# Preloading four token tiles and reordering the first stage of an attention and LoRA layer on eight cores

## The chip, the cores and the metric

One Trainium2 chip, all 8 cores, no traffic between them. The time is device microseconds of the slowest core; the profile and its trace show core 6, which was the slowest in the profiled execution.

## What is computed

One pre-norm layer on x of shape (4, 2048, 4096), float32 in and out. Cut to what matters:

```python
def attn(x):                       # x is layernormed; 8 KV heads of 128, 4 query groups
    q, k, v = x @ wq, x @ wk, x @ wv
    scores = softmax(einsum('bghqd,bhdk->bhqk', q, k) / sqrt(128))   # sums over the groups g
    values = einsum('bhqk,bhkd->bhqd', scores, v)
    return values @ wo
def ffn(x):                        # x is layernormed; A_eff, B_eff: gate's mix of 16 LoRAs
    return x @ kernel + bias + (x @ A_eff.T) @ B_eff.T + (x @ A_shared.T) @ B_shared.T
x = x + attn(layernorm(x))
x = x + ffn(layernorm(x))
```

Since the scores sum over the 4 query groups, the kernel sums the 4 slices of wq first and computes one Q for each KV head.

## The kernel before

Each core has one half of a sequence, 1024 "own" tokens (x_own), and needs K and V of the other half too (x_oth, 1024 tokens). Tokens come in 16 tiles of 128 (t = 0 to 7 other, 8 to 15 own). The program has no scheduler: each engine's list is written by hand, with semaphores between them.

**Stage 1, K and V of the other half.** For each tile t, SP loads it (2 MB, `xb<-x_oth` or `xb<-x_own`) into one of two buffers `xb`; tile t waits until tile t-2 is normalised (`a_norm`). VectorE takes its statistics (`bn1`, 8 instructions), ScalarE the square root and the normalised bf16 tile `xtm` (one buffer; `sqrt_norm`, which waits until TensorE has transposed the tile before), TensorE transposes it in four groups of eight 128x128 blocks into PSUM `psS` (`ln_t`), VectorE copies groups 0 and 1 and ScalarE groups 2 and 3 into the chunk `xc` (`evac_lt1`), which holds four tiles. xc0 has tiles 0 to 3, xc1 4 to 7, xc2 8 to 11, xc3 12 to 15; xc3 lies where xc0 was, so tiles 12 to 15 can be copied out only after group 29. Against the chunks TensorE multiplies 16 weight slices (K and V of 8 heads, loaded by POOL as float32 and cast to bf16 on the way into `ring`, 4 slots) in 32 groups `gi` of 32 matmuls (`proj_oth`): slices 0 to 3 on xc0 (groups 0 to 3), then on xc1 (groups 4 to 7), then slice by slice, and slices 14 and 15 on xc0 (28, 29) before xc1 (30, 31). The table `T_AFTER` says after which group a tile is transposed:

```python
T_AFTER = {0: 4, 1: 5, 2: 6, 3: 7, 9: 8, 11: 9, 13: 10, 15: 11}
```

Tiles 12 to 15 are transposed around the halves of groups 30 and 31.

**Stage 2, the heads.** For each of 8 heads six own groups (K, V, Q for own chunks xc2 and xc3; groups 32 to 37 are head 0's, in the order `FIRST_HEAD`) are cut into quarters of 8 matmuls, three to a step g, and laid between scores, softmax, transposes of P and P times V of the tiles of 128 queries. Q's weight slice comes as four loads in two halves, the last three accumulating (`add_wq`): each waits for the one before it on POOL. Every load of POOL's stands in one in-order list: K of head 0, Q parts 0 and 1, V of head 0, Q parts 2 and 3, K of head 1, and so on; V of head 0 waits for group 30 to free its slot. At steps 8 to 39 VectorE mixes LoRA's A and then B out of 32 tiles `lraw` (loaded by SP); the mixed A goes to HBM (`s_tmpa`).

**Stage 3, wo and the second layernorm**, then **stage 4, the big kernel** in 64 blocks of 128x512, of which the first four are computed while the last tile is normalised. Then 64 matmuls apply A (`psS<-xn2c,A_cat`, L837), four B (L820). A_cat is loaded here: `A_cat<-s_tmpa` by SP and `A_cat<-last` (the shared A, cast) by POOL, both in pieces of 32 numbers; B_cat's two halves right behind them on the same queues. ScalarE's list has a load of `res` for tile 7 (it waits for the store `s_xnew` of tile 7) ahead of its copy of A's product to `Ax_bf`.

## Time and profile before

| what | value |
| --- | --- |
| time, median of 3 runs | 1477.36 us (1476.84 to 1478.05) |
| profiled execution | 1481.19 us |
| its span on core 6 | 1479.6 us |
| spans of the 8 cores in it | 1466.4 to 1479.6 us |
| TensorE busy on core 6 | 1382.7 us (93%) |
| HBM read, written by core 6 | 305.70 MB, 34.08 MB |

The profiled execution took 1.6 us more than its slowest core's span, which is launch and end. TensorE is busy nearly all the time, so what a change can take away is what stands in its idle time and in matmuls run at a low clock; the idle time lies in the first 120 us, around 312 to 340 us, and at 1008 us.

### The profile page before, as it was taken

The page shows a single profiled execution, that of the slowest core. Times are in us where ns is not written, and L with a number is a line of the kernel's source. Part 1 is how long each engine was busy: PE and PEld are TensorE (multiplying, and loading weights), DVE is VectorE, ACT ScalarE, POOL GpSimd, SP SyncE. Part 2 cuts the span into 40 slices and gives each one's busy share as a digit, 9 for nine tenths or more (in the row PEclk, how much of TensorE's full clock was granted, in tenths as well). Part 3 has the DMA queues.
Part 4 walks back from the last instruction along what each step waited for, and adds up shares of the span by engine and source line. Part 5 has one row for each costly group of instructions (what it writes and reads, how often), then busy time and mean ns, then how long its engine had stood idle before and what let it go on. Part 6 is the DMA issues. An engine that isn't in the chain of part 4 may idle for free.

```text
span 1479.6 us, 20625 instructions; the slowest of 8 cores (1466.4 to 1479.6 us)
## 1 busy us (share of the span) xinstructions
PE 1382.7 (93%) x7936; PEld 701.2 (47%) x7936; DVE 606.0 (41%) x866; ACT 369.5 (25%) x385; POOL 93.3 (6%) x142
## 2 busy tenths in 40 slices
PE   1198999988999999999999999997999999999999
PEld 1144554444455555555555555553444444444443
DVE  3553241020566767765555696730311111111111
ACT  3352341142333333333333346450000000000000
POOL 0000000011110111101110000010000000000000
PEclk9599999998999999999999999998999999999999
DMA  8867674479998998979974547799977376485410
GB/s 212 213 201 182 145 193 113 80 146 152 143 177 157 180 165 160 179 135 144 144 118 70 143 171 232 295 193 219 191 193 159 106 177 135 122 186 117 117 57 36
DMA packets 56366, 231.54 MB, mean 156 GB/s; under 512 B 13840, under 2 KB 13840, under 8 KB 42768
## 3 DMA queue, kind: packets, MB, share of 16 engines
q0 software_dynamic: 23744, 109.59, 47.5%
q1 hardware_dynamic: 23312, 103.86, 20.4%
q10 hardware_dynamic: 9216, 16.78, 4.1%
q8 instruction: 67, 1.10, 0.3%
q14 instruction: 27, 0.22, 0.1%
HBM read 305.70 MB, written 34.08 MB: 230 GB/s over the span
## 4 chain that ended last, share of the span: by engine, by line
PE 84%; DMA 8%; DVE 4%; ACT 2%; issue 1%; DVEq 0%; SPq 0%; ACTq 0%; POOLq 0%
PE psP L645 35%; PE psS L814 15%; PE psP L814 7%; PE psP L787 5%; PE psT L730 4%; PE psS L717 4%; DMA xb<-x_oth 3%; PE psO L742 3%; PE psO L814 3%; PE psT L814 3%; DMA A_cat<-last 3%; DVE stats L486 2%; PE psS L639 2%; ACT xtm L304 2%; PE psS L837 1%
## 5 line engine op out<-in xcount | busy, mean ns | idle before, releaser
L645 PE MATMUL psP<-xc,ring 128*128 128x512 bf16 x2560 | 588.9, 381 | 17.8 <-DVE xc L495 17.8
L645 PEld LDWEIGHTS psP<-xc,ring 128*128 128x128 bf16 x2560 | 245.6, 98 | 290.1 <-issue 23.2
L814 PE MATMUL psS<-kerb,xn2c 128*128 128x512 bf16 x1024 | 226.6, 379 | 0.0
L516 DVE TENSOR_REDUCE asm<-psS 128x1 f32<-128x2048 f32 x64 | 146.5, 2289 | 102.8 <-PE psS L717 102.7
L386 ACT ACTIVATE P<-psS,asm 128x2048 bf16<-128x2048 f32 x64 | 125.9, 1967 | 170.3 <-DVE asm L516 148.9
L814 PEld LDWEIGHTS psS<-kerb,xn2c 128*128 128x128 bf16 x1024 | 97.6, 98 | 120.8 <-issue 7.5
L522 DVE COPY PT<-psT 128x1024 bf16<-128x1024 bf16 x128 | 88.3, 690 | 87.6 <-PE psT L730 87.5
L787 PE MATMUL psP<-wos,O_fm 128*128 128x512 bf16 x512 | 114.4, 379 | 0.3 <-DVE xr L566 0.3
L814 PE MATMUL psP<-kerb,xn2c 128*128 128x512 bf16 x512 | 113.6, 379 | 0.0
L486 DVE BATCH_NORM_STATS2 stats<-xb 128x6 f32<-128x512 f32 x128 | 77.5, 679 | 67.8 <-DMA xb<-x_oth 48.7
L622 DVE TENSOR_TENSOR res<-res,psS 128x512 f32<-128x512 f32 x32 | 22.0, 688 | 182.6 <-PE psS L820 182.6
L639 PE MATMUL psS<-idn,xtm 128*128 128x128 bf16 x512 | 40.8, 252 | 58.7 <-ACT xtm L304 58.3
L730 PEld LDWEIGHTS psT<-idn,P 128*128 128x128 bf16 x1024 | 67.2, 98 | 32.4 <-issue 5.8
L730 PE MATMUL psT<-idn,P 128*128 128x128 bf16 x1024 | 78.0, 219 | 3.1 <-DVE PT L522 3.1
L814 PEld LDWEIGHTS psP<-kerb,xn2c 128*128 128x128 bf16 x512 | 48.9, 98 | 59.8 <-issue 3.2
L787 PEld LDWEIGHTS psP<-wos,O_fm 128*128 128x128 bf16 x512 | 49.3, 98 | 56.7 <-issue 1.2
L614 DVE TENSOR_TENSOR res<-res,bias_sb 128x512 f32<-128x512 f32 x64 | 43.7, 684 | 64.7 <-DMA bias_sb<-bias_b 59.6
L639 PEld LDWEIGHTS psS<-idn,xtm 128*128 128x128 bf16 x512 | 38.2, 116 | 62.3 <-issue 61.1
L304 ACT ACTIVATE xtm<-xb,stats 128x4096 bf16<-128x4096 f32 x16 | 60.8, 3800 | 18.3 <-DVE stats L479 12.9
L880 POOL DMA_DIRECT2D ring<-wq x48 | 42.7, 896 | 253.8 <-DMA ring<-wq 248.6
L814 PE MATMUL psO<-kerb,xn2c 128*128 128x512 bf16 x256 | 57.1, 379 | 0.0
L814 PE MATMUL psT<-kerb,xn2c 128*128 128x512 bf16 x256 | 57.1, 379 | 0.0
(80 smaller groups left out, 872.6 us busy)
## 6 DMA issues: line engine op xcount, KB each, us to landing
ring<-wq POOLq DMA_DIRECT2D x64, 512.0 KB, 9.1
kerb<-ker POOLq DMA_DIRECT2D x32, 1024.0 KB, 20.1
xb<-x_oth SPq DMA_DIRECT2D x8, 2048.0 KB, 11.7
ring<-wk POOLq DMA_DIRECT2D x16, 1024.0 KB, 11.2
ring<-wv POOLq DMA_DIRECT2D x16, 1024.0 KB, 12.4
xb<-x_own SPq DMA_DIRECT2D x8, 2048.0 KB, 9.3
xr<-x_own SPq DMA_DIRECT2D x8, 2048.0 KB, 10.1
s_xnew<-xr SPq DMA_DIRECT2D x8, 2048.0 KB, 9.5
```

Of the source, the lines that this page charges most:

```text
L304: e.activation(dst, src, AF.Identity, scale=st(t, 4), bias=st(t, 5)).then_inc(a_norm, 1)
L386: e.activation(P[n % 2][:, :], psS[:, :], AF.Exp, bias=nmx[n % 2], accum_out=sexp[n % 2]).then_inc(a_exp, 1)
L486: op = e.bn_stats(st(t, 16 + 6 * k, 6), xb[t % 2][:, k * 512:(k + 1) * 512])
L516: e.tensor_reduce(nmx[n % 2], psS[:, :], AX.X, ALU.max, negate=True).then_inc(v_max, 1)
L522: e.tensor_copy(PT3[:, half * 8:(half + 1) * 8, (m % 2) * 128:(m % 2 + 1) * 128], psT3).then_inc(v_pt, 1)
L639: op = e.transpose(psL[:, g * 1024 + k * 128:g * 1024 + (k + 1) * 128], src[:, kc * 128:(kc + 1) * 128], idn[:, :])
L645: op = e.matmul(psP[gid % 2], w[:, kc * 128:(kc + 1) * 128], x[:, kc * CH:(kc + 1) * CH], start=(kc == 0), stop=(kc == NKC - 1))
L717: op = e.matmul(psS[:, c * 512:(c + 1) * 512], q, kk[:, (c % 2) * CH:(c % 2 + 1) * CH], start=True, stop=True)
L730: op = e.transpose(psTb[:, k * 128:(k + 1) * 128], P[m % 2][:, blk * 128:(blk + 1) * 128], idn[:, :])
L742: op = e.matmul(psO[:, 0:256], v[:, (blk % 8) * 128:(blk % 8 + 1) * 128], PT3[:, blk, :], start=(blk == 0), stop=(blk == 15))
L787: op = e.matmul(psP[w % 2], O_fm[:, hh * TOWN + qt * 128:hh * TOWN + (qt + 1) * 128], wos[cb][:, hh * 512:(hh + 1) * 512], start=(hh == 0) ...
L814: op = e.matmul(cbank[t], xt[:, kc * CH + (t % 4) * 128:kc * CH + (t % 4 + 1) * 128], kerb[j % 9][:, k * 512:(k + 1) * 512], start=(kc == ...
```

## The change

- Four buffers `xb` for tiles 0 to 7 (the two new ones lie in the place of xc2, which is free until tile 8 is copied out); tiles 0 to 3 are issued at once. Tiles 4 and 5 wait for weight slices 0 and 1 to land, 6 and 7 for tiles 4 and 5, tile 8 for tile 7; slice 0 (and 1 behind it) waits for tile 3, slice 2 for tile 4, slice 3 for tile 5.
- Two buffers `xtm` up to tile 11, one from tile 12.
- `T_AFTER`, and the lists of ScalarE and VectorE with it: tile 4 is transposed after group 1, 5 after 2, 6 and 7 after 3; tiles 12, 13, 14 after groups 29, 30, 31, and tile 15 in step g = 1 of head 0. VectorE copies tiles 3 to 7 out before the statistics of the next tile, and tiles 0 to 2 after them.
- Head 0's own groups: K, V and Q on xc2 first, then on xc3.
- A_cat has a place of its own; VectorE writes the mixed A into it directly and casts the shared A from a 33rd `lraw` tile. The scratch `s_tmpa`, both A_cat loads and their semaphores go.

```diff
--- before.py
+++ after.py
@@ -23,7 +23,7 @@
 KiB = 1024
 
 
-FIRST_HEAD = [("K", 0), ("V", 0), ("K", 1), ("Q", 0), ("V", 1), ("Q", 1)]
+FIRST_HEAD = [("K", 0), ("V", 0), ("Q", 0), ("K", 1), ("V", 1), ("Q", 1)]
 OTHER_HEADS = [("K", 0), ("K", 1), ("Q", 0), ("V", 0), ("V", 1), ("Q", 1)]
 
 LAG = 5
@@ -50,7 +50,7 @@
 
 OTH = sorted(((sl, c) for sl in range(16) for c in range(2)), key=lambda a: oth_group(*a))
 V_OTH = [gi for gi, (sl, c) in enumerate(OTH) if sl % 2]
-T_AFTER = {0: 4, 1: 5, 2: 6, 3: 7, 9: 8, 11: 9, 13: 10, 15: 11}
+T_AFTER = {1: (4,), 2: (5,), 3: (6, 7), 9: (8,), 11: (9,), 13: (10,), 15: (11,), 29: (12,), 30: (13,), 31: (14,)}
 
 LN2T_AFTER = {4: 0, 5: 1, 7: 2, 9: 3, 11: 4, 13: 5, 15: 6}
 
...
@@ -118,9 +117,10 @@
     lraw = [sb("lraw0", [128, 1024], F32, 50), sb("lraw1", [128, 1024], F32, 54)]
     lacc = sb("lacc", [128, 1024], F32, 58)
     lout = sb("lout", [128, 1024], BF16, 62)
-
-    xb = [sb("xb0", [128, D], F32, 96), sb("xb1", [128, D], F32, 112)]
-    xtm = sb("xtm", [128, D], BF16, 128)
+    A_cat = sb("A_cat", [128, 2 * 1024], BF16, 203.5)
+
+    xb = [sb(f"xb{i}", [128, D], F32, off) for i, off in enumerate((96, 112, 64, 80))]
+    xtm = [sb("xtm0", [128, D], BF16, 128), sb("xtm1", [128, D], BF16, 192)]
     P = [sb("P0", [128, 2048], BF16, 96), sb("P1", [128, 2048], BF16, 100)]
     PT = sb("PT", [128, 16 * 256], BF16, 104)
     O_fm = sb("O_fm", [128, NH * TOWN], BF16, 112)
...
@@ -159,6 +158,20 @@
     psT3 = psTb.rearrange("p (b q) -> p b q", q=128)
     A3 = A_cat.rearrange("p (kc r) -> p kc r", r=64)
 
+    def x_buf(t):
+        return t % 4 if t < 8 else t % 2
+
+    def x_loads(t):
+        return t // 4 + 1 if t < 8 else (t - 8) // 2 + 3
+
+    def xtm_buf(t):
+
+        return xtm[t % 2 if t < 12 else 0]
+
+    def xtm_before(t):
+
+        return t - 2 if t <= 12 else t - 1
+
     def st(t, i, n=1):
         o = 64 * (t % 2)
         return stats[:, o + i:o + i + n]
...
@@ -231,22 +243,27 @@
         def sync_prog(e):
             e.dma_start(out=idn[:, :], in_=ident).then_inc(d_idn, 16)
             e.dma_start(out=gate_b[:, :], in_=gate_bi).then_inc(d_gate, 16)
+
             for t in range(16):
                 src = x_oth if t < 8 else x_own
-                if t >= 2:
-                    e.wait_ge(a_norm, t - 1)
-                e.dma_start(out=xb[t % 2][:, :], in_=src[(t % 8) * 128:(t % 8 + 1) * 128, :]).then_inc(d_x[t % 2], 16)
+                if t >= 4:
+                    e.wait_ge(a_norm, t - 3 if t < 10 else t - 1)
+                if t in (4, 5):
+                    e.wait_ge(d_ring[t - 4], 16)
+                if t in (6, 7):
+                    e.wait_ge(d_x[t - 6], 32)
+                if t == 8:
+                    e.wait_ge(d_x[3], 32)
+                e.dma_start(out=xb[x_buf(t)][:, :], in_=src[(t % 8) * 128:(t % 8 + 1) * 128, :]).then_inc(d_x[x_buf(t)], 16)
 
             e.wait_ge(t_grp, 32)
-            for k in range(32):
+            for k in range(33):
                 if k >= 2:
                     e.wait_ge(v_lora, k - 1)
-                e.dma_start(out=lraw[k % 2][:, :], in_=(lat if k < 16 else lbt)[k % 16]).then_inc(d_lraw[k % 2], 16)
-                if k == 17:
-                    e.wait_ge(v_lout, 1)
-                    e.dma_start(out=s_tmpa, in_=lout[:, :]).then_inc(d_tmp[0], 16)
+                src = lat[k] if k < 16 else lbt[k - 16] if k < 32 else last
+                e.dma_start(out=lraw[k % 2][:, :], in_=src).then_inc(d_lraw[k % 2], 16)
             e.wait_ge(v_lout, 2)
-            e.dma_start(out=s_tmpb.rearrange("r (a c) -> (r a) c", a=4), in_=lout[:, :]).then_inc(d_tmp[1], 16)
+            e.dma_start(out=s_tmpb.rearrange("r (a c) -> (r a) c", a=4), in_=lout[:, :]).then_inc(d_tmp, 16)
 
             def load_xr(qt):
                 e.dma_start(out=xr[qt][:, :], in_=x_own[qt * 128:(qt + 1) * 128, :]).then_inc(d_xr[qt], 16)
@@ -277,9 +294,7 @@
             store_xnew(6)
             e.wait_ge(a_norm, 23)
             e.wait_ge(d_xnew[6], 16)
-            e.wait_ge(d_tmp[0], 16)
-            e.dma_start(out=A3[:, :, 0:32], in_=s_tmpa.rearrange("p (kc r) -> p kc r", r=32)).then_inc(d_acat[0], 16)
-            e.wait_ge(d_tmp[1], 16)
+            e.wait_ge(d_tmp, 16)
             e.dma_start(out=B_cat[0:32, :], in_=s_tmpb).then_inc(d_bcat[0], 16)
             store_xnew(7)
             e.wait_ge(a_norm, 24)
@@ -299,12 +314,12 @@
                 e.wait_ge(v_ln[t % 2], 5 * (t // 2) + 3)
                 e.activation(st(t, 3), st(t, 2), AF.Sqrt).then_inc(a_sqrt, 1)
                 e.wait_ge(v_ln[t % 2], 5 * (t // 2) + 5)
-                if t >= 1:
-                    e.wait_ge(t_lt, 4 * t)
+                if 2 <= t < 16:
+                    e.wait_ge(t_lt, 4 * xtm_before(t) + 4)
                 e.activation(dst, src, AF.Identity, scale=st(t, 4), bias=st(t, 5)).then_inc(a_norm, 1)
 
             def norm1(t):
-                sqrt_norm(t, xb[t % 2][:, :], xtm[:, :])
+                sqrt_norm(t, xb[x_buf(t)][:, :], xtm_buf(t)[:, :])
 
             def evac_lt1(t):
                 for g in (2, 3):
@@ -333,29 +348,36 @@
 
             norm1(0)
             norm1(1)
-            evac_lt1(0)
-            norm1(2)
-            evac_lt1(1)
-            norm1(3)
+            for t in (0, 1):
+                evac_lt1(t)
+                norm1(t + 2)
             evac_lt1(2)
             evac_lt1(3)
-            norm1(4)
-            for gi in range(31):
+            for gi in range(32):
+                if gi in (2, 3):
+                    norm1(gi + 3)
                 evac_oth(gi)
                 if gi >= 1 and gi - 1 in V_OTH:
                     evac_vt_oth(gi - 1)
-                if gi in T_AFTER:
-                    evac_lt1(T_AFTER[gi])
-                    norm1(T_AFTER[gi] + 1)
-                if gi == 29:
-                    norm1(13)
-                    evac_lt1(12)
-                    norm1(14)
-                    evac_lt1(13)
-            norm1(15)
-            evac_lt1(14)
-            evac_lt1(15)
-            evac_oth(31)
+                if gi == 0:
+                    norm1(4)
+                elif gi in (1, 2):
+                    evac_lt1(gi + 3)
+                elif gi == 3:
+                    evac_lt1(6)
+                    norm1(7)
+                    evac_lt1(7)
+                    norm1(8)
+                elif gi == 6:
+                    norm1(9)
+                elif gi in (9, 11, 13):
+                    evac_lt1(T_AFTER[gi][0])
+                    norm1(T_AFTER[gi][0] + 2)
+                elif gi == 15:
+                    evac_lt1(11)
+                elif gi in (29, 30, 31):
+                    norm1(gi - 16)
+                    evac_lt1(gi - 17)
 
             def evac_own(gid):
                 h, j = divmod(gid - 32, 6)
@@ -393,6 +415,8 @@
                     evac_vt_oth(31)
                 if r in (1, 5):
                     evac_own(32 + 6 * h + (0 if r == 1 else 3))
+                if g == 1:
+                    evac_lt1(15)
                 if n >= 3 and n % 2 == 1:
                     evac_o((n - 3) // 2)
                 if r in (2, 6):
@@ -479,11 +503,11 @@
                 e.tensor_scalar(st(t, 5), st(t, 0), st(t, 4), -1.0, ALU.mult, ALU.mult).then_inc(v_ln[t % 2], 1)
 
             def bn1(t):
-                e.wait_ge(d_x[t % 2], 16 * (t // 2 + 1))
+                e.wait_ge(d_x[x_buf(t)], 16 * x_loads(t))
                 if t >= 2:
                     e.wait_ge(a_norm, t - 1)
                 for k in range(8):
-                    op = e.bn_stats(st(t, 16 + 6 * k, 6), xb[t % 2][:, k * 512:(k + 1) * 512])
+                    op = e.bn_stats(st(t, 16 + 6 * k, 6), xb[x_buf(t)][:, k * 512:(k + 1) * 512])
                 op.then_inc(v_ln[t % 2], 1)
                 ln_aggr(t)
 
@@ -496,19 +520,20 @@
 
             bn1(0)
             ln_scale(0)
-            for t in range(1, 13):
-                bn1(t)
-                evac_lt1(t - 1)
+            for t in range(1, 16):
+                if 4 <= t <= 8:
+                    evac_lt1(t - 1)
+                if 10 <= t <= 13:
+                    evac_lt1(t - 2)
+                if t != 14:
+                    bn1(t)
+                if t == 13:
+                    bn1(14)
                 ln_scale(t)
-            bn1(13)
-            bn1(14)
-            ln_scale(13)
-            evac_lt1(12)
-            ln_scale(14)
-            evac_lt1(13)
-            bn1(15)
-            evac_lt1(14)
-            ln_scale(15)
+                if t <= 3:
+                    evac_lt1(t - 1)
+                if t >= 13:
+                    evac_lt1(t - 1)
             evac_lt1(15)
 
             def max_s(n):
@@ -542,9 +567,10 @@
                                            ALU.mult, ALU.add).then_inc(v_lora, 1)
                 if n == 15:
                     e.wait_ge(v_lora, k + 1)
-                    if k == 31:
-                        e.wait_ge(d_tmp[0], 16)
-                    e.tensor_copy(lout[:, :], lacc[:, :]).then_inc(v_lout, 1)
+                    if k == 15:
+                        e.tensor_copy(A3[:, :, 0:32], lacc.rearrange("p (kc r) -> p kc r", r=32)).then_inc(v_lout, 1)
+                    else:
+                        e.tensor_copy(lout[:, :], lacc[:, :]).then_inc(v_lout, 1)
 
             for g in range(64):
                 n = g - LAG
@@ -558,6 +584,9 @@
                     scale_p(n)
                 if 8 <= g < 40:
                     lora(g - 8)
+                if g == 40:
+                    e.wait_ge(d_lraw[0], 16 * 17)
+                    e.tensor_copy(A3[:, :, 32:64], lraw[0].rearrange("p (kc r) -> p kc r", r=32)).then_inc(v_lout, 1)
 
             def add_wo(w):
                 qt, cb = divmod(w, 8)
@@ -669,22 +698,13 @@
 
             e.wait_ge(d_idn, 16)
             for t in range(4):
-                ln_t(t, xtm)
-            for gi in range(30):
+                ln_t(t, xtm_buf(t))
+            for gi in range(32):
                 proj_oth(gi, range(32))
                 if gi >= 1 and gi - 1 in V_OTH:
                     vt_oth(gi - 1)
-                if gi in T_AFTER:
-                    ln_t(T_AFTER[gi], xtm)
-            ln_t(12, xtm)
-            proj_oth(30, range(16))
-            ln_t(13, xtm)
-            proj_oth(30, range(16, 32))
-            vt_oth(29)
-            ln_t(14, xtm)
-            proj_oth(31, range(16))
-            ln_t(15, xtm)
-            proj_oth(31, range(16, 32))
+                for t in T_AFTER.get(gi, ()):
+                    ln_t(t, xtm_buf(t))
 
             def proj_own(h, j):
 
@@ -705,7 +725,7 @@
 
             def scores(n):
                 h, i = divmod(n, 8)
-                e.wait_ge(a_grp, own_group(h, "Q", i // 4) + 1)
+                e.wait_ge(a_grp, max(own_group(h, "Q", i // 4), own_group(h, "K", 1)) + 1)
                 if n == 0:
                     e.wait_ge(v_lt, 32)
                     e.wait_ge(a_lt, 32)
@@ -760,6 +780,8 @@
                 proj_own(h, 3 * r)
                 if g == 0:
                     vt_oth(31)
+                if g == 1:
+                    ln_t(15, xtm_buf(15))
                 if n >= 3 and n % 2 == 1:
                     pv((n - 3) // 2, g // 8)
                 if n >= 0:
@@ -829,8 +851,7 @@
                     ker_quarter(0, t, q)
                 if q == 1:
                     ln_t(23, x2tm)
-            e.wait_ge(d_acat[0], 16)
-            e.wait_ge(d_acat[1], 16)
+            e.wait_ge(v_lout, 3)
             e.wait_ge(a_lt, 64)
             for c in range(2):
                 for kc in range(NKC):
@@ -881,9 +902,9 @@
 
             for n in range(16):
                 if n == 0:
-                    e.wait_ge(d_x[1], 16)
-                if n == 1:
-                    e.wait_ge(d_x[1], 32)
+                    e.wait_ge(d_x[3], 16)
+                if n in (2, 3):
+                    e.wait_ge(d_x[n - 2], 32)
                 load_slice(n, (wv if n % 2 else wk)[n // 2])
             load_slice(slice_of(0, "K"), wk[0])
             add_wq(0, 0)
@@ -925,7 +946,6 @@
                 if j == 3:
                     e.wait_ge(a_norm, 23)
                     e.wait_ge(d_xnew[6], 16)
-                    e.dma_start(out=A3[:, :, 32:64], in_=last.rearrange("p (kc r) -> p kc r", r=32)).then_inc(d_acat[1], 16)
                     e.dma_start(out=B_cat[32:64, :], in_=lbst).then_inc(d_bcat[1], 16)
 
         with nc.Block() as block:
```

In the order of the instructions, TensorE from group 28 to the first scores. In names, the digit after a name is the buffer, and the number behind the underscore is the program's; `psS<-idn,xtm` is a tile's 32 transposes, `psT` or `psO<-idn,vf` those of a V group. Before:

```order
L645 MATMUL psP1<-xc0_43,ring3_68 128x512 x32
L639 MATMUL psS<-idn_86,xtm_60 128x128 x32
L645 MATMUL psP0<-xc1_44,ring2_67 128x512 x16
L639 MATMUL psS<-idn_86,xtm_60 128x128 x32
L645 MATMUL psP0<-xc1_44,ring2_67 128x512 x16
L667 MATMUL psT<-idn_86,vf0_90 128x128 x4
L639 MATMUL psS<-idn_86,xtm_60 128x128 x32
L645 MATMUL psP1<-xc1_44,ring3_68 128x512 x16
L639 MATMUL psS<-idn_86,xtm_60 128x128 x32
L645 MATMUL psP1<-xc1_44,ring3_68 128x512 x16
L645 MATMUL psP0<-xc2_45,ring0_65 128x512 x8
```

The changed program at the same place:

```order
L674 MATMUL psP1<-xc0_43,ring3_72 128x512 x32
L668 MATMUL psS<-idn_90,xtm0_63 128x128 x32
L674 MATMUL psP0<-xc1_44,ring2_71 128x512 x32
L696 MATMUL psT<-idn_90,vf0_94 128x128 x4
L668 MATMUL psS<-idn_90,xtm0_63 128x128 x32
L674 MATMUL psP1<-xc1_44,ring3_72 128x512 x32
L668 MATMUL psS<-idn_90,xtm0_63 128x128 x32
L674 MATMUL psP0<-xc2_45,ring0_69 128x512 x8
L696 MATMUL psO<-idn_90,vf1_95 128x128 x4
L674 MATMUL psP0<-xc2_45,ring0_69 128x512 x24
L668 MATMUL psS<-idn_90,xtm0_63 128x128 x32
L674 MATMUL psP1<-xc2_45,ring2_71 128x512 x32
```

Between two tiles' transposes there is now a whole group instead of half of one, and the fourth tile's stand four quarters into head 0.

VectorE around tiles 6 and 7 of the changed program (BN_STATS are a tile's statistics, COPY xc1 is half of a tile being copied out; before, each tile's statistics stood ahead of the copy of the tile before it):

```order
L510 BN_STATS stats_92<-xb2_61 128x6 x8
L494 BN_AGGR stats_92<-stats_92 128x2
L496 TENSOR_SCALAR stats_92<-stats_92 128x1
L501 RECIPROCAL stats_92<-stats_92 128x1
L503 TENSOR_SCALAR stats_92<-stats_92 128x1
L519 COPY xc1_44<-psS 128x8x128 x2
L510 BN_STATS stats_92<-xb3_62 128x6 x8
```

The copy of tile 6 now stands between the statistics of tiles 6 and 7.

## Rows read from the trace of the kernel before

**Rows 1.** Who waited for whom on TensorE, core 6: us in total, times, longest

```profile
PE psS L639 <- ACT xtm L304: 58.3, 8, 24.7
PE psP L645 <- DVE xc L495: 17.8, 2, 14.9
PE psS L837 <- DMA A_cat<-last: 10.6, 1, 10.6
```

**Rows 2.** Timeline of TensorE, 0 to 135 us: start, us, line, tiles, count

```profile
75.09 8.79 PE L645 MATMUL psP<-xc,ring 128*128 128x512 bf16 x32 [14.90 <-DVE xc L495]
...
85.51 7.07 PE L645 MATMUL psP<-xc,ring 128*128 128x512 bf16 x32
92.42 1.95 PE L639 MATMUL psS<-idn,xtm 128*128 128x128 bf16 x32
94.20 7.07 PE L645 MATMUL psP<-xc,ring 128*128 128x512 bf16 x32
...
119.29 8.75 PE L645 MATMUL psP<-xc,ring 128*128 128x512 bf16 x32 [2.90 <-DVE xc L495]
```

**Rows 3.** Timeline of VectorE, 0 to 135 us

```profile
12.91 4.84 DVE L486 BATCH_NORM_STATS2 stats<-xb 128x6 f32<-128x512 f32 x8 [12.91 <-DMA xb<-x_oth]
...
101.48 4.85 DVE L486 BATCH_NORM_STATS2 stats<-xb 128x6 f32<-128x512 f32 x8 [4.86 <-DMA xb<-x_oth]
...
107.02 1.29 DVE L495 COPY xc<-psS 128x1024 bf16<-128x1024 bf16 x2
```

**Rows 4.** Timeline of ScalarE, 0 to 135 us

```profile
108.84 3.80 ACT L304 ACTIVATE xtm<-xb,stats 128x4096 bf16<-128x4096 f32 x1 [1.49 <-DVE stats L479]
```

**Rows 5.** Timeline of POOL, 0 to 420 us: its loads by time of issue

```profile
19.47 0.67 POOL L862 DMA_DIRECT2D ring<-wk  x1 [18.77 <-DMA xb<-x_oth]
...
323.02 0.55 POOL L862 DMA_DIRECT2D ring<-wv  x1 [14.92 <-PE psP L645]
...
351.11 0.53 POOL L878 DMA_DIRECT2D ring<-wq  x1 [3.87 <-DMA ring<-wq]
```

**Rows 6.** DMA issues at 44.5 to 60 us: KB each, us to landing

```profile
ring<-wv POOLq DMA_DIRECT2D x1, 1024.0 KB, 34.9
...
xb<-x_oth SPq DMA_DIRECT2D x1, 2048.0 KB, 19.1
```

**Rows 7.** DMA issues at 316 to 317 us

```profile
xb<-x_own SPq DMA_DIRECT2D x1, 2048.0 KB, 9.0
```

**Rows 8.** Tiles xb (first row) and ring at 280 to 400 us: landing times, min, median, max

```profile
DMA to landing us min/median/max: 8.8/10.2/23.3
...
DMA to landing us min/median/max: 7.2/9.1/18.7
```

**Rows 9.** Timeline of TensorE, 290 to 350 us

```profile
310.60 1.95 PE L639 MATMUL psS<-idn,xtm 128*128 128x128 bf16 x32
...
337.11 3.57 PE L639 MATMUL psS<-idn,xtm 128*128 128x128 bf16 x32 [8.16 <-ACT xtm L304]
```

**Rows 10.** Timeline of ScalarE, 280 to 400 us: the copy of a finished V group

```profile
358.76 0.60 ACT L374 ACTIVATE vf<-psP 128x512 bf16<-128x512 f32 x1 [6.37 <-PE psP L645]
```

**Rows 11.** Spans of the cores and their mean granted TensorE clock

```profile
core 6: 1479.6 us, clock 0.973
core 7: 1468.1 us, clock 0.978
```

**Rows 12.** Timeline of TensorE at A_cat: core 6, then core 7

```profile
1019.05 16.47 PE L837 MATMUL psS<-xn2c,A_cat 128*64 128x512 bf16 x64 [10.64 <-DMA A_cat<-last]
...
1006.53 14.00 PE L837 MATMUL psS<-xn2c,A_cat 128*64 128x512 bf16 x64
1022.20 0.59 PE L820 MATMUL psP<-B_cat,Ax_bf 64*128 64x512 bf16 x2 [1.67 <-ACT Ax_bf L462]
```

**Rows 13.** Windows of core 6: PE, PEld, DVE, ACT, POOL busy, PEclk, DMA share, GB/s

```profile
1008.00:1019.00 11.00, 0.41 (x2) 0.00 (x0) 0.00 (x0) 0.00 (x0) 0.00 (x0) 0.61 1.06 248
```

**Rows 14.** Groups by line on core 6: LoRA's cast on VectorE

```profile
L547 DVE CAST lout<-lacc x2: 693/694/694, 522.2 to 648.1; 128x1024 bf16<-128x1024 f32 x2
```

More of the change, by code:

```diff
@@ L103, in build_nc @@
     s_xnew = nc.dram_tensor("s_xnew", [TOWN, D], F32, kind="Internal").ap()
-    s_tmpa = nc.dram_tensor("s_tmpa", [128, 1024], BF16, kind="Internal").ap()
     s_tmpb = nc.dram_tensor("s_tmpb", [32, D], BF16, kind="Internal").ap()
@@ L143, in build_nc @@
     kerb = [sb(f"kerb{i}", [128, D], BF16, off) for i, off in enumerate((192, 168, 176, 184, 50, 136, 128, 144, 160))]
-    A_cat = sb("A_cat", [128, 2 * 1024], BF16, 96)
     B_cat = sb("B_cat", [64, D], BF16, 100)
@@ L183, in build_nc @@
         d_gate = sem("d_gate")
-        d_x = [sem("d_x0"), sem("d_x1")]
+        d_x = [sem(f"d_x{i}") for i in range(4)]
         d_ring = [sem(f"d_ring{i}") for i in range(5)]
@@ L187, in build_nc @@
         d_lraw = [sem("d_lraw0"), sem("d_lraw1")]
-        d_tmp = [sem("d_tmpa"), sem("d_tmpb")]
+        d_tmp = sem("d_tmp")
         d_wos = [sem(f"d_wos{i}") for i in range(8)]
@@ L192, in build_nc @@
         d_ker = [sem(f"d_ker{i}") for i in range(9)]
-        d_acat = [sem("d_acat0"), sem("d_acat1")]
         d_bcat = [sem("d_bcat0"), sem("d_bcat1")]
```

## Prediction

> **What bounds the kernel now.** I read the waits of TensorE first, since the page has it 93% busy: of its idle time 58.3 us wait for normalised x tiles, 17.8 for chunks copied out, 10.6 for A_cat [rows 1]. The timelines place them. In stage 1 the first projection starts at 75.09 and the fifth, which needs tiles 4 to 7, at 119.29 [rows 2]; from there TensorE runs through to the transposes of tile 12 at 310.60, which I call T. Then tile 15 comes late (8.16 us of idle before 337.11, [rows 9]), and the group after the next two ends such that head 0's third own group starts at 358.7 (the copy of the second starts at 358.76, [rows 10]), T+48.1. Last, A_cat: 10.64 us, and the 64 matmuls behind it take 16.47 us where core 7, which hardly waited, needs 14.00 [rows 12]; over the idle 11 us the granted clock averages 0.61 of full speed, so most of it was at the lower level, 1.2 GHz [rows 13], and the first of those matmuls ran at it too. Everything after is TensorE at full speed. So three stretches decide, and the rest moves along with them.
>
> **Reads in stage 1.** Tiles 0 and 1, issued together, land at 12.91 and 19.47 [rows 3, 5]: in order, 6.6 us apart. Three weight slices and two x tiles, each 2 MB to read, are in flight from 44.7 us; the last slice took 34.9 us [rows 6], so 79.6 - 44.7 = 34.9 for five, 6.75 each after some 1.2 of latency. I take 6.6 for x alone, 6.75 in a mixture. Before, the queue runs dry whenever SP waits for a tile to be normalised, and the seventh tile's successor lands only at 101.48 [rows 3].
>
> **Changed stage 1, step by step.** Tiles 0 to 3 land at 12.9, 19.5, 26, 33. Statistics, root, normalising: a tile's normalising starts 108.84 - 101.48 = 7.4 us after it lands, 1.3 of it the copy between [rows 3, 4], so 6.1, and takes 3.8 [rows 4]. The first projection then starts near 51 instead of 75, as VectorE no longer takes tile 4's statistics first. That alone gives nothing: the fifth projection ends the stage, and it needs tile 7. The eight reads left (slices 0 to 3, tiles 4 to 7) start at 33 + 2.3 (an estimate: tile 0, issued at 2 and landed at 12.9, has 4.3 us beside its 6.6, and I give half of that to a gap between two transfers of which the second waits for the first) = 35.3. Tile 7 is last, at 35.3 + 8 x 6.75 = 89.3, tile 6 at 82.6. Now VectorE's new order bites: tile 7's statistics stand behind tile 6's copy. Tile 6: normalised from 88.7 to 92.5, two groups of eight transposes at the low clock 1.8 (half of 3.57, [rows 9]), a copy of 0.7: 95.0. Tile 7: normalised 101.1 to 104.9. From there to the fifth projection it is as before, 119.29 - 112.64 = 6.65 [rows 2, 4]: **111.6, a gain of 7.7 us**. The four projections and four tiles' transposes before it take 8.8 + 3 x 6.9 + 4 x 1.8 = 36.7 from 51 [rows 2], 88, so they are not the bound; the second xtm buffer is worth nothing beyond this. Bounds: nothing, if the waits between loads cost what the reads win; 37 us, if reads took only 4.5 us (see the first rival) and TensorE's own 36.7 from 45 became the end.
>
> The Trainium skill (HBM Reference, Specifications) gives some 358 GB/s per core with both cores of a domain reading; by it a tile would take 5.9 us (estimate) and the fifth projection would start some 10 us earlier still. The trace's 6.6 us is 318 GB/s, measured with all cores reading, and the sum goes by that.
>
> **T to head 0's third group.** A group lasts 6.9 us, a tile's transposes 1.8 [rows 2], a V group's 0.2. Changed order: tile 12, group 30, tile 13, group 31, tile 14: 1.8 + 6.9 + 0.2 + 1.8 + 6.9 + 1.8 = T+19.4, then four quarters and V's transposes, T+26.5. Tiles 13 and 14 have a whole group to be normalised (3.8) and copied: no wait. Tile 15's load still waits for tile 13 to be normalised, T+5.9, issue T+6.1. It took 9.0 us before, with little beside it [rows 7], 19.1 beside weight slices [rows 6]; as V of head 0 is now issued at T+8.9 (group 30's end) instead of T+12.4 [rows 5], I take 13: T+19. Normalised T+25.2 to 29.0 (ScalarE then still copies tile 14, 1.9, before the last transposes), transposes end near T+32. Two quarters of step 1 and two of step 2 later the third group could start: T+38.9.
>
> That third group is now Q, not K. Q's last part had landed when POOL went on at 351.11, 28.1 us after V's issue at 323.02 [rows 5], some 27.6 without POOL's own delay; Q was the fourth group then and had until 358.7 + 6.9 = 365.6. Now V is issued at T+8.9, and more stands beside it: some 4 us more of tile 15, and two lraw loads of 0.5 MB, released by group 31 at T+17.9, some 1.7 each. T+8.9 + 27.6 + 5.8 = T+42.3. So **TensorE waits about 3.4 us for Q, and the third group starts at T+42.3 instead of T+48.1: a gain of 5.8 us**. Ends: if everything lands early, T+35.2 (12.9 gained); if both remaining rounds of Q take the longest landing there, 18.7 us [rows 8], T+47.3 (0.8 gained). K and V of head 1 are issued behind Q, into slots that free with groups 31 and 35, and are needed seven steps later. Scores 0 waits for K instead of Q to be copied, the same 1 us.
>
> **A_cat.** Core 6 loses the wait of 10.64 and 16.47 - 14.00 = 2.47 us [rows 12]: 1466.5. Another core then ends last: core 7 (1468.1, [rows 11]) had no such wait, but 1.67 us for Ax_bf, whose copy stands on ScalarE behind a load that waits for the store of the last xnew, and that store stood on SP behind A_cat's pieces; it goes too: 1466.4. So the slowest is at 1466.5, whichever it is. Two bf16 casts and a third of 0.69 us [rows 14] lie on VectorE in step 40, where LoRA's own work has ended: nothing; were it exposed, 0.7. The 33rd lraw load of 1.7 us of DMA time: nothing. B_cat's pieces are 8 KB or whole rows and no longer queue behind A_cat.
>
> **Sum.** Against the profiled execution: 1481.19 - 1479.6 = 1.6 around the span; 1466.5 + 1.6 - 7.7 - 5.8 = 1454.6. The median of the runs is 3.8 us under that execution, which I put down to shorter waits for A_cat; these go, so nothing is taken off for it. Forecast 1455 us, 22 under the median.
>
> **Rivals.**
> - *Faster reads.* Four tiles queued leave no gaps. The shortest landing, 8.8 us [rows 8], less tile 0's fixed 4.3 is 4.5 us a tile; half-way to 6.75 is 5.6, and eleven reads ahead of tile 6 save 12 us: 1443. By the figure of the Trainium skill's page above it would be 1445 (estimate). Against it, the five queued reads of rows 6 went at 6.75. 0.07.
> - *Stage 1 gains nothing.* Each tile from 4 on costs a serial 6.1 + 3.8 + 2.5 once VectorE's copy stands first; if x4 and x5 are also held up by the ring loads that they must wait for, the fifth projection stays at 119: 1462. 0.10.
> - *Late tile 15 and Q*, by the upper bound above: 1460. 0.15.
> - *A_cat's wait is passed on* to B_cat (landing 40 us after issue was seen only with A_cat ahead) or to ker slices 4 to 7: up to 13 us back, 1468. 0.09.
> - *The four x loads don't land in order* but together near 33: the change then doesn't bring the first tile early. Statistics start at 33, a tile each 7.7 us, first projection 73, 36.7 of work: 110. No loss: 1455. 0.03.
> - *Slower.* Head 0's Q sits in TensorE's list ahead of everything. It costs whatever Q lands after T+38.9. It decides against the change once Q lands some 26 us later than I say, T+68. The two remaining rounds would have to take the 34.9 us of the deepest queue [rows 6] each: T+9.9 + 69.8 = T+79.7, 37 us more, 1492. Before, V and both rounds together took 28.1. 0.02.
>
> My forecast itself has 0.54. **Range** 1446 to 1468: the case of faster reads and the slower one lie outside (0.09), with some of the tails. Differences under 0.2% (3 us) can't be told from none here. Faster by more: every case but the last, 0.96; within: 0.02; slower: 0.02.
>
> **What the next profile would show.** First projection near 51 us, fifth near 112; before the fifth, VectorE's statistics of tile 7 start when tile 6 is copied, not when tile 7 lands. Waits for xtm 50 to 70 us, most of it now before the fifth projection. Tile 15's transposes wait 1 to 4 us; the third own group waits for `ring<-wq` about 3 us. No wait at L837's successor, all cores within a few us of each other. Wrong would be: fifth projection before 105 or after 117, a wait for Q over 8 us, any wait at A_cat's or B_cat's matmuls, or new waits for `ring` between group 5 and 27.

## The result and the profile after

The changed kernel takes 1462.12 us (median; 1459.82 to 1508.05), the kernel before in the same session 1477.39. The ratio is 0.989 (95% interval 0.9872 to 0.9907): 16 us less, 1.1%. In some executions of any kernel some cores run TensorE at a lower granted clock than the others, as in the one of 1508.05; they are left out of the times and ratios below, and such cores of a trace out of the readings, but for the two ratios that are called too high. The other four executions are at 1459.82 to 1464.15, their median is 1460.3. The profiled execution took 1464.15 us; its slowest core was core 4.

Spans of the cores in the changed kernel, where those of before were 1466.4 to 1479.6:

```profile
core 0: 1457.3 us, clock 0.986
core 1: 1451.6 us, clock 0.992
...
core 4: 1462.6 us, clock 0.983
```

The waits of TensorE on core 4, as in [rows 1]:

```profile
PE psS L668 <- ACT xtm L319: 50.7, 7, 24.7
PE psP L674 <- DMA ring<-wk: 8.0, 1, 8.0
PE psP L674 <- DMA ring<-wq: 5.2, 1, 5.2
```

The wait for `A_cat` is gone and that for `xc` nearly so. Two weight slices, neither waited for before, now stop the engine: slice 2 of stage 1 and the last part of head 0's Q. (On four other cores slice 3 does too, for 0.6 to 1.5 us.) TensorE's timeline in stage 1, core 4, against [rows 2]:

```profile
51.21 15.94 PE L674 MATMUL psP<-xc,ring 128*128 128x512 bf16 x64 [1.32 <-ACT xc L329]
67.08 1.95 PE L668 MATMUL psS<-idn,xtm 128*128 128x128 bf16 x32
77.03 9.77 PE L674 MATMUL psP<-xc,ring 128*128 128x512 bf16 x32 [8.00 <-DMA ring<-wk]
...
86.85 1.95 PE L668 MATMUL psS<-idn,xtm 128*128 128x128 bf16 x32
89.02 7.07 PE L674 MATMUL psP<-xc,ring 128*128 128x512 bf16 x32 [0.22 <-DVE xc L519]
99.43 3.46 PE L668 MATMUL psS<-idn,xtm 128*128 128x128 bf16 x32 [3.34 <-ACT xtm L319]
112.54 3.57 PE L668 MATMUL psS<-idn,xtm 128*128 128x128 bf16 x32 [9.65 <-ACT xtm L319]
117.54 7.07 PE L674 MATMUL psP<-xc,ring 128*128 128x512 bf16 x32 [1.43 <-ACT xc L329]
```

The first projection starts 24 us earlier, the fifth less than 2. VectorE, same core, between them (the whole timeline's statistics and copies from tile 5 on):

```profile
67.79 1.29 DVE L519 COPY xc<-psS 128x1024 bf16<-128x1024 bf16 x2 [4.92 <-PE psS L668]
69.00 4.83 DVE L510 BATCH_NORM_STATS2 stats<-xb 128x6 f32<-128x512 f32 x8
...
87.57 1.29 DVE L519 COPY xc<-psS 128x1024 bf16<-128x1024 bf16 x2 [12.12 <-PE psS L668]
88.78 4.83 DVE L510 BATCH_NORM_STATS2 stats<-xb 128x6 f32<-128x512 f32 x8
...
101.89 4.83 DVE L510 BATCH_NORM_STATS2 stats<-xb 128x6 f32<-128x512 f32 x8
```

Read this as a chain. Statistics of tile 5 start at 69.00. Its transposes stand on TensorE behind the projection with slice 2, which waits 8.00 us; so the copy of tile 5 comes at 87.57, and only then the statistics of tile 6, though tile 6 had landed at 80.5 (issued at about 56.3, 24.2 us). Tile 7 had landed by 89.6 (22.0 us from its issue) and its statistics start at 101.89. Slice 2 itself took 20 us, in this view of the DMA issues at 55.9 to 57.5 us:

```profile
xb<-x_oth SPq DMA_DIRECT2D x1, 2048.0 KB, 24.2
ring<-wk POOLq DMA_DIRECT2D x1, 1024.0 KB, 19.8
```

The second stretch, TensorE from tile 12's transposes (T = 307.16) to the first scores on core 4, against [rows 9]:

```profile
307.16 1.95 PE L668 MATMUL psS<-idn,xtm 128*128 128x128 bf16 x32
...
335.40 1.50 PE L668 MATMUL psS<-idn,xtm 128*128 128x128 bf16 x24 [1.54 <-ACT xtm L319]
...
337.58 7.07 PE L674 MATMUL psP<-xc,ring 128*128 128x512 bf16 x32
349.89 16.77 PE L674 MATMUL psP<-xc,ring 128*128 128x512 bf16 x64 [5.25 <-DMA ring<-wq]
367.72 0.59 PE L737 MATMUL psS<-koth,qown 128*128 128x512 bf16 x2 [1.06 <-ACT kown L389]
```

Tile 15 is 1.54 us late instead of 8.16, and the third own group starts at T+42.7 instead of T+48.1. But it starts after 5.25 us of idle, and the 64 matmuls from there take 16.77 us where 64 at full speed take 13.97 (a row of the run with one xtm buffer, shown in the last section). The granted clock of that stretch is the third number from the end:

```profile
349.89:366.66 16.77, 16.77 (x64) 6.86 (x64) 0.00 (x0) 0.60 (x1) 2.29 (x3) 0.83 0.81 118
```

0.83 is the mean over a first part at the lower level, 1.2 GHz (0.50 from 350 to 355 us), and the rest at 2.4 GHz (1.00 from 356 us). The Trainium skill (TensorE: Matmul & The Clock Gate, What's actually happening) says that an idle TensorE drops to the 1.2 GHz level; the row agrees.

Last, `A_cat` on the same core, against [rows 12]:

```profile
997.39 3.61 PE L836 MATMUL psP<-kerb,xn2c 128*128 128x512 bf16 x16 [1.41 <-DMA kerb<-ker]
...
1004.38 14.00 PE L858 MATMUL psS<-xn2c,A_cat 128*64 128x512 bf16 x64
```

Because the slowest core is another one than before, the comparison by stretches is made over all eight cores, from the same rows of each core's timeline. "Fifth" is the start of the fifth projection; "T to scores" goes to the first `psS<-koth,qown`; "scores to A" ends at the first matmul with `A_cat`.

| mean of the 8 cores, us | before | after |
| --- | --- | --- |
| first projection | 73.9 | 51.1 |
| fifth projection | 117.1 (114.2 to 119.3) | 114.7 (112.1 to 117.5) |
| fifth to T | 191.7 | 189.7 |
| T to scores | 62.7 (62.2 to 63.1) | 59.2 (57.2 to 60.7) |
| scores to A | 640.1 (634.4 to 645.5) | 634.9 (634.4 to 636.7) |
| A to the end | 460.6 | 458.1 |

How far another execution would move these means is seen from two runs below that leave stage 1 as in the changed kernel: their fifth projection starts at 114.5 (V of head 0 behind Q's third part) and 116.3 (old order of head 0's groups) on the mean. So the 2.3 us gained in stage 1 could as well be 0.8 to 2.6.

Core 6 alone went from 1479.6 to 1457.5: 4.6 in stage 1, 1.9 to T, 2.6 to the scores, 10.5 to the matmuls with `A_cat` and 2.4 from there on, together the 22.1. Core 4 was the fastest before (1466.4) and gains 3.8 only; in stage 1 it lost 3.3.

### The profile page after: what moved, and what is told of

Read it like the earlier page. It is cut to its first block, busy times and chain, and to the rows that moved or that the text cites. A ratio compares the mean times of both kernels' runs of the same rounds, so it can differ in the third digit from the quotient of the medians.

```text
span 1462.6 us, 20625 instructions; the slowest of 8 cores (1451.6 to 1462.6 us)
## 1 busy us (share of the span) xinstructions
PE 1384.0 (95%) x7936; PEld 700.8 (48%) x7936; DVE 606.0 (41%) x867; ACT 369.8 (25%) x385; POOL 90.4 (6%) x141
## 4 chain that ended last, share of the span: by engine, by line
PE 85%; DMA 10%; DVE 2%; issue 1%; ACT 1%; SPq 0%; POOL 0%; DVEq 0%; ACTq 0%; POOLq 0%
PE psP L674 35%; PE psS L836 15%; PE psP L836 7%; PE psP L809 5%; PE psT L750 4%; PE psS L737 4%; PE psO L762 3%; PE psO L836 3%; PE psT L836 3%; DMA xb<-x_oth 3%; DMA kerb<-ker 2%; DMA ring<-wq 2%; DMA ring<-wk 2%; PE psS L668 2%; PE psS L858 1%
```

## The experiments

Each ratio is to the kernel before, run in turns with it on one chip. The chip is not the same for all of them (1477.39 to 1479.74 us for the kernel before), so runs are compared by their ratios. My theory of the stage 1 loss: copy out of tile t-1, statistics, normalising and transposing of tile t form one serial chain, and slice 2's wait pushes it once more. The first three runs take these apart.

**VectorE's statistics of tiles 5 to 8 ahead of the copies.**

```diff
-                if 4 <= t <= 8:
+                if t == 4:
                     evac_lt1(t - 1)
...
                     bn1(14)
+                if 5 <= t <= 8:
+                    evac_lt1(t - 1)
                 ln_scale(t)
```

> The changed kernel, but VectorE takes the statistics of tiles 5 to 8 ahead of the copy of the tile before (tile 4's stay behind tile 3's copy). Theory (a serial chain copy, statistics, normalise, transpose of 13.1 us a tile sets tiles 6 and 7): the fifth projection starts near 109 us on core 4 instead of 117.5, 6 to 8 us earlier on every core, and the time falls to about 1455. Rival (the last x tile's landing at 89.6 sets it): the fifth projection stays within 1 us, 1462.

Runs at 1453.26 to 1459.47 us, ratio 0.9855 (0.9839 to 0.9872). The fifth projection starts at 105.9 to 111.8 on the eight cores, mean 108.1 instead of 114.7. VectorE on its slowest core, core 7:

```profile
78.56 4.85 DVE L510 BATCH_NORM_STATS2 stats<-xb 128x6 f32<-128x512 f32 x8 [5.25 <-DMA xb<-x_oth]
86.08 1.29 DVE L519 COPY xc<-psS 128x1024 bf16<-128x1024 bf16 x2 [1.94 <-PE psS L670]
89.70 4.85 DVE L510 BATCH_NORM_STATS2 stats<-xb 128x6 f32<-128x512 f32 x8
```

Tile 6's statistics now start as it lands, at 78.56, although TensorE still waits 6.06 us for slice 2. Of the 6.7 us that the fifth projection gains on the mean, the time gains 4 to 5; 0.7 goes between it and T (190.4 on the mean). "On every core" was too much: the gain is 7.4 to 10.6 on six cores, 2.7 and 0.5 on the other two.

**Slice 2 issued early, alone.**

```diff
-                if n in (2, 3):
-                    e.wait_ge(d_x[n - 2], 32)
+                if n == 3:
+                    e.wait_ge(d_x[0], 32)
```

> The changed kernel, but weight slice 2 is issued right behind slices 0 and 1 and no longer waits for tile 4. Theory (the 8.0 us wait of the third group for slice 2 is handed on by the chain to tiles 5, 6 and 7): that wait goes, tile 5 is transposed near 76 to 80 us instead of 86.9, and the fifth projection starts 4 to 6 us earlier, about 1457. Rival (the total of reads is what counts): tile 5 lands later by what slice 2 takes, and the fifth projection stays within 1.5 us.

1461.89, 1462.06 and 1463.79 us, against 1477.8 for the kernel before: 0.989 to 0.991. The ratio, 0.9953 (0.9908 to 0.9998), is too high. No gain: slice 2's wait is gone, but slices and x share the reads, so tile 4 landed at 61.80 instead of 56.41 (core 4), and the chain starts from there:

```profile
61.80 4.84 DVE L510 BATCH_NORM_STATS2 stats<-xb 128x6 f32<-128x512 f32 x8 [12.60 <-DMA xb<-x_oth]
...
75.04 4.83 DVE L510 BATCH_NORM_STATS2 stats<-xb 128x6 f32<-128x512 f32 x8
...
88.01 4.83 DVE L510 BATCH_NORM_STATS2 stats<-xb 128x6 f32<-128x512 f32 x8
...
101.24 4.83 DVE L510 BATCH_NORM_STATS2 stats<-xb 128x6 f32<-128x512 f32 x8
```

13.1 us a tile (39.44 over three steps), and the fifth projection at 116.89, where the changed kernel has 117.54. So with the new order on VectorE a delay ahead of tile 5's transposes is carried to the end of the stage, and slice 2's wait and a later tile 4 are two such delays of about the same size. Not tried: tile 5's transposes ahead of the projection with slice 2, as in the kernel before.

**Both.**

> Statistics first and slice 2 issued early together. Theory (with VectorE's order mended the fifth projection is held by slice 2's wait, 6.3 us, and then by the last tile's landing near 89.5 plus 16): it starts near 105 us instead of 107 to 112, time about 1455. Rival (slice 2 in front makes tile 4 land 5.4 us later, near 61.8, and the chain of tiles 4 to 7 hands that on): no earlier than with statistics first alone, 1457 to 1459.

1454.87 to 1457.21 us, ratio 0.9843 (0.9827 to 0.9859), the same as the statistics alone; the fifth projection starts at 107.1 on the mean against 108.1.

**The LoRA part alone,** on the kernel before: `A_cat` in its own place, mixed and cast there by VectorE, both loads and the scratch gone; the diff is the change's own for these lines, of which this is the end that TensorE sees.

```diff
-            e.wait_ge(d_acat[0], 16)
-            e.wait_ge(d_acat[1], 16)
+            e.wait_ge(v_lout, 3)
```

> The kernel before with only the LoRA part of the change: A_cat at its own place, written by VectorE, no loads of it in stage 4. Theory (the wait for A_cat and the low clock behind it are worth up to 13 us on the slowest core, and nothing else changes): no wait at L837's matmuls, 14.0 us for them, first scores to A_cat's matmuls 634.4 us on every core, all cores near 1466, time 1468. Rival (the DMA time is only passed on to B_cat or ker): a new wait of 4 to 10 us there and a time above 1472.

1467.31 to 1469.42 us, ratio 0.994 (0.9927 to 0.9952): 8.9 us. The spans are 1462.5 to 1465.8. Core 6 of it:

```profile
997.34 3.61 PE L812 MATMUL psP<-kerb,xn2c 128*128 128x512 bf16 x16 [1.07 <-DMA kerb<-ker]
...
1004.34 14.00 PE L834 MATMUL psS<-xn2c,A_cat 128*64 128x512 bf16 x64
```

Nearly all of the wait is gone for good; some 1 us comes back as a wait for a `ker` slice (scores to A 634.7 to 635.9 over the cores).

**V of head 0 behind Q's third part on POOL,** against the wait for Q.

```diff
             add_wq(0, 1)
-            load_slice(slice_of(0, "V"), wv[0])
             add_wq(0, 2)
+            load_slice(slice_of(0, "V"), wv[0])
             add_wq(0, 3)
```

> The changed kernel, but POOL issues head 0's V behind part 2 of Q instead of ahead of it, so that part 2 doesn't wait for group 30 to free V's slot. Theory (the third own group waits for Q since its last two rounds start only then): the wait for ring<-wq of 4 to 5.5 us goes to under 1, tile 12's transposes to the first scores takes about 55.5 us instead of 57.2 to 60.7, time about 1457.5. Rival (the queue's total is full there and V is then late): a wait for ring<-wv of the same size takes its place, 1462.

1460.01 to 1462.05 us; the ratio, 0.9886 (0.9869 to 0.9903), is that of the change, so the theory's 1457.5 was missed. The wait for Q is gone, but Q's third part now travels beside tile 15. Core 4:

```profile
336.98 2.79 PE L668 MATMUL psS<-idn,xtm 128*128 128x128 bf16 x32 [3.47 <-ACT xtm L319]
339.56 21.74 PE L674 MATMUL psP<-xc,ring 128*128 128x512 bf16 x96
362.36 0.59 PE L737 MATMUL psS<-koth,qown 128*128 128x512 bf16 x2 [1.05 <-ACT kown L389]
```

Here T is 306.82, so the scores start at T+55.5; on the other cores up to T+59.5. Part of the gain went back into waits for `ker` (scores to A 635.2 to 637.8).

**The same with the statistics first.**

> Statistics first, and V of head 0 issued behind part 2 of Q. Theory (the two mends lie in different stretches and add up): fifth projection at 107 to 112 us, tile 12's transposes to first scores 55.5 to 58.5 us, time about 1454 (1457.6 less 3 to 4). Rival (what is won is given back at the third stage's waits for ker slices): 1457.

1455.07 to 1458.31 us, ratio 0.9846 (0.9832 to 0.986), where the statistics alone gave 0.9855: the two can't be told apart. T to scores is 0.8 us shorter on the mean (57.8 against 58.6), and scores to A 1.7 longer (636.3 against 634.6), as the rival has it.

**Head 0's groups in the order of before,** everything else as changed.

```diff
-FIRST_HEAD = [("K", 0), ("V", 0), ("Q", 0), ("K", 1), ("V", 1), ("Q", 1)]
+FIRST_HEAD = [("K", 0), ("V", 0), ("K", 1), ("Q", 0), ("V", 1), ("Q", 1)]
```

> The changed kernel with head 0's groups in the old order K, V, K, Q, V, Q. Theory (the wait for Q comes from putting Q third while its last parts land 40 us after tile 12's transposes): Q has 6.9 us more, the wait falls from 4 to 5.5 us to under 1, and the third group (K on xc3) doesn't wait for tile 15, which is copied by then; tile 12's transposes to first scores 55.5 to 56.5 us, time about 1458. Rival (the group on xc3 waits for tile 15's copy): a wait of 2 to 5 us for xc takes its place, 1462.

1456.34 and 1455.70 us, ratio 0.9843 (0.9825 to 0.9862). T to scores falls to 50.3 to 54.9, mean 52.0, against 59.2, which is more than the theory had (55.5 to 56.5). Core 0:

```profile
333.06 1.50 PE L668 MATMUL psS<-idn,xtm 128*128 128x128 bf16 x24
...
335.22 20.88 PE L674 MATMUL psP<-xc,ring 128*128 128x512 bf16 x96
357.15 0.59 PE L737 MATMUL psS<-koth,qown 128*128 128x512 bf16 x2 [1.05 <-ACT qown L393]
```

K on xc3 comes third and needs no new weights, Q lands behind it: three groups run in 20.88 us without a gap, at full speed. The theory counted the wait alone; the matmuls at the low clock behind it went too. The new order of head 0's groups costs 7 us of this stretch and 4 to 7 of the whole.

**One xtm buffer** in the changed kernel, with ScalarE's and VectorE's lists put back to fit.

```diff
-        return xtm[t % 2 if t < 12 else 0]
+        return xtm[0]
...
-        return t - 2 if t <= 12 else t - 1
+        return t - 1
```

> The changed kernel with one xtm buffer; tiles 9 to 12 are then normalised one place later (after groups 9, 11, 13, 15), as they must be. Theory (the second buffer is worth nothing, since each tile's normalising waits for its statistics, not for the buffer): first projection within 2 us of 51, fifth within 1.5 us of 112 to 117.5, time 1462. Rival (it lets tiles 0 to 3 overlap): the first projection comes 4 us later and the fifth with it, 1466.

1462.22 to 1466.23, ratio 0.9896 (0.9881 to 0.9912). The first projection starts at 52.7 instead of 51.1 on the mean, so the buffer brings it 1.6 us forward; the fifth starts at 116.0 instead of 114.7, which is within what executions of one and the same stage 1 differ by (114.5 to 116.3); the time is the same within its uncertainty.

**Statistics first and the old order of head 0's groups.**

> The changed kernel with both mends: VectorE's statistics of tiles 5 to 8 ahead of the copies (as in e1) and head 0's groups in the order of before (as in e7). Theory (two separate losses, one in stage 1, one in stage 2): the fifth projection starts at 106 to 112, as in e1, and tile 12's transposes to the first scores take 50.3 to 55 us, as in e7; the gains of e1 and e7 over the changed kernel add, and the median comes near 1450. Rival (an earlier stage 2 finds its tiles not yet landed or ker late): the stretch from the transposes to the first scores is 58 or more, or waits for ker rise beyond 3 us, and the median stays at 1455 to 1457, as with either mend alone.

1448.83 to 1451.81, ratio 0.9801 (0.9788 to 0.9814): 29 us under the kernel before. The fifth projection starts at 106.3 to 110.5 (mean 109.2) and T to scores is 50.6 to 52.9. Both mends add: the ratios of the two alone fall by 0.0035 and 0.0047, 0.0082 together, and this by 0.0089.

**That with slice 2 early.**

> e10 with slice 2 of K's weight issued early too. Theory (with the statistics first, the chain of tiles 5 to 8 is no longer started by slice 2's wait): the same as e10 within 1 us, as e3 was the same as e1. Rival (slice 2 is what ends last once the statistics are first): the fifth projection starts 3 us or more before that of e10, and the time is 3 us under it.

1447.67 to 1452.37 us; the ratio, 0.9814 (0.9777 to 0.985), has one of 1466.94 in it and is too high. The fifth projection starts at 107.3 on the mean, 1.9 earlier, and the time can't be told from the run above.

## Why the prediction was right or wrong

The forecast was 1455 and the kernel stands at 1460.3: inside the range, in the three stretches that were named, with two of the three terms too large. Some of the nearness is luck. The sum starts from a profiled execution, 3.8 us above its median, and took nothing off for that; the changed kernel's profiled execution is again 3.9 above its median, so like for like the sum's 1454.6 stands against 1464.15. The number 1460 is also that of the rival "late tile 15 and Q", but not its case: its third group was to start at T+47.3, and starts at T+43.2 at the latest.

- **Reads, first tiles: right.** POOL saw tile 3 at 32.34, 19.5 us after tile 0: 6.5 each, in order, so the rival in which they land together is out. The first projection starts at 50.2 to 51.8 (forecast 51). Tile 7 landed at 89.6 (89.3), tile 6 at 80.5 (82.6). The rival of faster reads is out: the five reads that land from 67.5 to 89.6 took some 7 us each (36.1 us from 53.5, with the end of tile 4's among them). The Trainium skill (HBM Reference, Specifications) gives some 358 GB/s for each core with both of a domain reading; here 6.5 us for 2 MB is 323, and the measurement decides.
- **Stage 1, 7.7 us: the step that failed.** The mean gain is 2.3 us (0.8 to 2.6, see the table above), and the fifth projection starts at 112.1 to 117.5 where I had 111.6. I let the chain begin at tile 6's landing and had no term for TensorE waiting for slice 2. In the run it begins at tile 4's landing, 56.41 on core 4, and no tile later waits for its own transfer. Three steps of 13.1 from there and the 15.65 from tile 7's statistics to the fifth projection (117.54 - 101.89) would make 111.4; that this is the forecast's 111.6 is luck, as another chain gives it, and by luck the first omission cost nothing. The second did: slice 2 came 5.1 to 8.0 us late over the cores, tile 5's transposes stand behind it, and the step from tile 5's statistics to tile 6's took 19.8 instead of 13.1. This is in part the rival "stage 1 gains nothing" (0.10), and by its mechanism, the serial chain with loads that hold each other up. That the order on VectorE decides is shown by the first run; that slice 2 alone doesn't cure it, by the second. That the wait for slice 2 is what kept the chain from 111.4 is read from the timeline: the run without that wait also moved tile 4, so none shows it by itself.
- **T to head 0's third group, 5.8 us: the start was right, the price behind it missing.** T+42.2 to T+43.2 on the five cores where tile 15 is late by 1.2 to 2.0 us, T+39.6 to T+41.0 on the other three (forecast T+42.3), and the wait for Q 4.2 to 5.5 (3.4). The 5.8 us added for Q's neighbours is not the sum of the parts named there, 4 + 2 x 1.7 = 7.4, by which the wait would have been 5.0 and the start T+43.9; that T+42.3 is so near is in part luck. And behind that wait two groups ran partly at 1.2 GHz, 2.8 us more on core 4, a cost that I had counted for the wait for `A_cat` and not for this one (the clock row above). The stretch gained 3.5 on the mean. And I priced only what Q's wait left of the gain, and never asked what the old order would have gained with tile 15 early: 10.7, as the run with it shows. The new order was a loss inside a change that gained.
- **A_cat: right.** 1466.5 for the slowest core without the wait; alone it gave 1465.8, and 14.00 us for the matmuls on every core. The rival that the wait is passed on came true for 0.7 to 2.3 us, at `ker`, on three cores.
- **Second xtm buffer: nothing, right** for the time, within what can be measured; the first projection it brings 1.6 us forward.
- **From the fifth projection to T** the change gained 2.0 us that I hadn't seen. Of this 1.7 is the fifth group, which before ran in 8.75 us behind its idle [rows 2] and now in 7.07; the rest stays open.
- The spans differ by 11.0 us over the cores. "All within a few" was too narrow: slice 2's wait and the rest of stage 1 differ by core.

The sum put right: `A_cat` alone leaves 1468.9 (its median); less 2.3, 2.0 and 3.5 is 1461.1, and the kernel is at 1460.3. The terms are means over the cores of one execution, and the time is that of the slowest core: stage 1 alone may be off by 1.5, so that the two agree so closely is luck too.

## What to carry over

When loads are moved earlier, follow the engine that touches each tile twice: if its copy of one tile stands ahead of the statistics of the next, the order in its list makes a serial chain that no transfer can shorten, and the chain must be added up from its first link, not from the last tile's landing. A wait on TensorE costs its idle time and can cost slow matmuls behind it; count both for every new wait, not only for the one removed. Test the parts of a bundle apart: here one part cost 4 to 7 us of what the others had won, and without it and with the statistics first the kernel takes some 1450 us instead of 1460.

## What the runs showed of the hardware

- A weight load with its cast (2 MB read, 1 MB written), issued while two 2 MB x loads were under way or queued on the other queue, took 19.8 and 20.5 us; the first one of stage 1, with only slice 1 behind it on its own queue, 9.9 us. Slice 2 did not get an even share from its issue on. On core 4 it was issued at 56.78, and its queue moved nothing until about 61; over the eight cores some 4 us pass so, and for slice 0, with nothing else under way, 1 to 3. Why is open: on all eight cores the queue starts within 1 us of the end of VectorE's statistics of tile 4 (61.26 on core 4), but those and the issue are both released by tile 4's landing, so the traces can't tell a cause from a coincidence. From 60 us to slice 2's landing the two queues (packets, MB written, share of the DMA engines' time) stand at:

```profile
q0 software_dynamic: 167, 1.24, 51.6%
q1 hardware_dynamic: 185, 2.70, 49.6%
```

  q0 has the weight slices, so its 1.24 MB are 2.48 MB read, slice 3's first part (issued at 68.03) among them; q1 has x. The Trainium skill (DMA: Bandwidth & Descriptors, Queues, rings and completion order) says that each DMA engine takes a packet in turn from every queue that has work; 167 packets against 185 agree. So about half of the reads went to each side, and the 20 us come from the late start, the half share and slice 3.
- After 5.25 us of idle, TensorE needed 2.8 us more for the next 64 matmuls; after 1.43 us of idle, the 32 matmuls of the fifth projection took the full-speed 7.07. The length of the wait alone doesn't tell. Core 6 with one xtm buffer, then core 6 with the statistics first, the same place of the program:

```profile
345.15 13.97 PE L670 MATMUL psP<-xc,ring 128*128 128x512 bf16 x64 [3.81 <-DMA ring<-wq]
333.82 15.66 PE L676 MATMUL psP<-xc,ring 128*128 128x512 bf16 x63 [2.86 <-DMA ring<-wq]
```

  After 3.81 us of idle the granted clock is 1.00 all through; after 2.86 us it is 0.53 and 0.66 in the first two windows of some 2 us.
